# Order of the products in the expert loop and place of the first maxima units in a one-core language-model tower

**Profiler page.** One profiled execution on the slowest core, in us unless ns is written; L12 is line 12 of the kernel. 1 busy time (PEld: TensorE's weight loads), 2 busy tenths in 40 slices (PEclk: granted clock), 3 DMA queues, 4 the chain that ended last, 5 costly groups with the idle time before them and its releaser, 6 DMA issues.

```text
span 622.4 us, 10708 instructions
## 1 busy us (share of the span) xinstructions
PE 538.9 (87%) x3640; PEld 224.1 (36%) x3640; DVE 414.1 (67%) x802; ACT 305.6 (49%) x630; POOL 228.9 (37%) x236
## 2 busy tenths in 40 slices
PE   0289998998767979898999999999899989999996
PEld 0145555555322323243334333344333322332331
DVE  6457888888587879887886766865146458444443
ACT  2045555555312435555765776867643343434432
POOL 6776777740000000101010010010166655687774
PEclk9999999999956989899999999999999999999999
DMA  3410333333210001000000000000000000000000
GB/s 74 95 19 13 96 92 88 97 88 84 83 41 1 2 1 52 8 1 2 1 2 1 2 1 2 2 2 1 2 0 2 9 1 9 9 9 9 6 4 17
DMA packets 18791, 15.98 MB, mean 26 GB/s; under 512 B 10161, under 2 KB 15025, under 8 KB 18737
## 3 DMA queue, kind: packets, MB, share of 16 engines
q1 hardware_dynamic: 14896, 13.05, 7.6%
q0 software_dynamic: 3072, 2.14, 2.4%
q10 hardware_dynamic: 768, 0.10, 0.1%
HBM read 11.77 MB, written 3.41 MB: 24 GB/s over the span
## 4 chain that ended last, share of the span: by engine, by line
issue 56%; PE 20%; POOL 18%; DVE 3%; POOLq 2%; ACT 1%; DVEq 0%; ACTq 0%
PE ps L1447 11%; POOL emb L467 10%; PE ps L1460 7%; POOL embw L462 5%; POOL pexp L524 1%; DVE pexp L1108 1%; POOLq L505 1%; POOL rr L509 1%; PE ps L1467 1%; POOL h_all L511 1%; PE ps L1372 0%; ACT pexp L703 0%; PE ps L1382 0%; DVE tk L1039 0%; ACT hT L697 0%
## 5 line engine op out<-in xcount | busy, mean ns | idle before, releaser
L685 ACT ACTIVATE pexp<-ps 128x512 f32<-128x512 f32 (+3 forms) x320 | 155.8, 537 | 110.2 <-PE ps L1309 53.8
L934 DVE TENSOR_REDUCE mxc<-ps 128x1 f32<-128x512 f32 (+3 forms) x280 | 173.9, 670 | 53.3 <-PE ps L1278 34.5
L1278 PE MATMUL ps<-Ks,Qs 96*128 96x512 bf16 (+3 forms) x320 | 108.9, 368 | 16.2 <-DVE mxc L934 13.4
L1309 PE MATMUL ps<-Qs,Ks 99*128 99x512 bf16 (+3 forms) x320 | 108.5, 356 | 5.1 <-ACT pexp L685 3.7
L1108 DVE TENSOR_TENSOR pexp<-pexp,ps 128x512 f32<-128x512 f32 x88 | 60.5, 687 | 77.3 <-POOL pexp L524 54.3
L499 POOL TENSOR_SCALAR var<-var 128x4 f32<-128x4 f32 x8 | 1.5, 193 | 292.3 <-DVE var L979 292.3
L703 ACT ACTIVATE pexp<-ps 128x512 f32<-128x512 f32 x88 | 52.3, 597 | 89.6 <-PE ps L1447 86.3
L1447 PE MATMUL ps<-products,w 64*128 64x512 f32 x352 | 93.8, 631 | 2.0 <-DVE pexp L1108 2.0
L1324 PE MATMUL ps<-pexp,Vn 128*32 128x512 f32 (+3 forms) x640 | 77.6, 558 | 1.2 <-ACT hT L643 0.7
L467 POOL DMA_INDIRECT emb<-table,rows x64 | 63.4, 990 | 19.5 <-issue 19.5
L524 POOL TENSOR_TENSOR pexp<-pexp,rp 128x512 f32<-128x512 f32 x44 | 55.6, 1274 | 36.1 <-ACT pexp L703 27.1
(11 more groups left out here) (182 smaller groups left out, 609.6 us busy)
## 6 DMA issues: line engine op xcount, KB each, us to landing
Qs<-qk_parts SPq DMA_DIRECT2D x48, 64.0 KB
qk_parts<-qkp SPq DMA_DIRECT2D x8, 288.0 KB, 2.5
csb<-cos SPq DMA_DIRECT2D x8, 192.0 KB, 2.8
csb<-sin SPq DMA_DIRECT2D x8, 192.0 KB, 2.9
Ks<-qk_parts SPq DMA_DIRECT2D x48, 32.0 KB
emb<-table,rows POOLq DMA_INDIRECT x64
out<-fin SPq DMA_DIRECT2D x8, 128.0 KB, 1.9
w<-w SPq DMA_DIRECT2D x2, 352.0 KB, 5.4
```

The source lines that it names most:

```text
L685: a.activation(pexp[:, g % 2, h, off:], score_bank(g, h)[:, off:], ACT.Exp, scale=float(HD) ** -0.5).then_inc(exp_ok, 1)
L934: v.tensor_reduce(mxc[:, h:h + together, t, c], unit_bank(u)[:, 0:together * w].rearrange("p (h s) -> p h s", s=w), AX, ALU.max).then_inc( ...
L1278: last_mm = mm(dst, Qs[0:KSC, BLOCKS[j], h + i, t * P:(t + 1) * P], Ks[0:KSC, j // BPS * BPS + c, (h + i) // 2, 0:w], start=True, stop=(c ...
L1309: last = mm(dst[:, off:], Ks[:, i // BPS * BPS + s // TPB, h // 2, s % TPB * P:(s % TPB + 1) * P], Qs[:, BLOCKS[i], h, off:], start=True, ...
```

**Timings so far.**

| what | value |
|---|---|
| median of 3 runs | 624.43 us (624.06 to 626.44) |
| profiled execution, its own time | 624.18 us |
| its span in the profile | 622.4 us |
| PE (TensorE) busy | 538.9 us, 87% |
| DVE (VectorE) busy | 414.1 us, 67% |
| ACT (ScalarE) busy | 305.6 us, 49% |
| POOL (GpSimd) busy | 228.9 us, 37% |

**Computes.**

```python
h = tok(x, shared_embedding, hash_weights)        # 2 x 2048 tokens, C = 64, two hashed rows a token
r = layernorm(h)                                  # linear attention, 8 heads, causal, no softmax
h = h + einsum('bhtu,hij,buj->bti', tril(einsum('bti,hij,buj->bhtu', r, Q, r)), E, r)
x = layernorm(h)
# softmax attention, NH = 4 heads of 16, NKV = 2, rope, causal
x = x + (softmax(mask(rope(q) @ rope(k).T / 4)) @ v) @ wo.T      # q, k, v from rmsnorm(x)
flat = rmsnorm(x)
weights = top2(softmax(flat @ router_w.T))                       # 8 experts, normalised
for e in range(8):
    out += weights[:, e:e+1] * ((silu(flat @ w1[e].T) * (flat @ w3[e].T)) @ w2[e].T)
return h + x + out
```

**Modification.** In the experts VectorE multiplies silu by the second bank into a ring of three tiles (`hu`, on the memory of `emb`), and GpSimd then multiplies by the shares into one of six tiles; gates wait for VectorE's product instead of the last one; the downs are grouped in twos within a block and taken about one pair later; the last down of a block is split into two matmuls, the copy of a finished block moves by a tile, and several events move by a tile. At the end of the linear blocks eight of the eleven first maxima units stand inside and right behind the last block, the sums that split q and k of the last two blocks and the last block's input normalisation are on GpSimd (with a power in place of ScalarE's root), twelve later units instead of eight stand before the first score, and a row of maxima is brought by one DMA instead of three.

```diff
-        SLOTS = NH
+        hh_tiles = [pexp[:, 1, s, :] for s in range(NH)] + [pexp[:, 0, s, :] for s in (2, 3)]
+        HU, SLOTS = RING, len(hh_tiles)
-        EARLY = 8
+        EARLY = 12
+        FROM_CHUNKS = (2, 4, 6, 8)
-                give(u, (6, 7, 4, 5)[u % 4] if u < U_END[0] else (3, 4, 5)[u % 3])
+                give(u, u % 2 if u < FROM_CHUNKS[2] else u % 4 if u < U_END[0] else (3, 4, 5)[u % 3])
...
# GpSimd
+            def last_input(n): ...      # mean, two powers, hn and x_all of the last block
+            last_sum(NBLK - 2); last_high(NBLK - 2); last_middle(NBLK - 2)
             for q in range(NBLK * NKT):
-                pool.wait_ge(sg_ok, at(q))
+                pool.wait_ge(hu_ok, at(q))
                 pool.wait_ge(shares_ok, at(n))
-                wait(pool, hh_ok, at(q - 2))
-                tt(sgs[:, q % 2, :], sg[:, q % 2, :], share_tiles[n], ALU.mult).then_inc(sgs_ok, 1)
+                wait(pool, w2_done, at(q - SLOTS))
+                tt(hh_tiles[q % SLOTS], hu[:, q % HU, :], share_tiles[n], ALU.mult).then_inc(hh_ok, 1)
...
# ScalarE
-            post_roots(NBLK - 1)
-                for g in range(3):
-                    act.dma_start(Qs[KSC + g:KSC + g + 1, ...], mrow[g * NH * TPB:(g + 1) * NH * TPB, :])
+                act.dma_start(Qs[KSC:KROWS, BLOCKS[j], :, :]..., mrow[:, :]).then_inc(m_in, 16)
-                wait(act, sgs_ok, at(q - 2))
+                wait(act, hu_ok, at(q - 2))
-                if j == 2 and n:
+                if n and j == 3 - n % 2:
                     finish_copy(n - 1)
...
# VectorE
+                else:
+                    maxima(0, FROM_CHUNKS[0])
                 if n:
                     post_rotate(n - 1)
-            rest_of_high(NBLK - 2)
+            maxima(FROM_CHUNKS[0], FROM_CHUNKS[2])
             post_add(NBLK - 1)
             post_mean(NBLK - 1)
-            post_center(NBLK - 1)
-            maxima(0, 3)
-            rest_of_middle(NBLK - 2)
-            maxima(3, U_END[0])
+            maxima(FROM_CHUNKS[2], FROM_CHUNKS[3])
+            maxima(FROM_CHUNKS[3], U_END[0])
             maxima(U_END[0], U_END[0] + EARLY)
...
                 dve.wait_ge(gu_ps, at(q))
-                dve.wait_ge(sgs_ok, at(q))
-                wait(dve, w2_done, at(q - SLOTS))
-                v.tensor_tensor(hh[:, q % SLOTS, :], sgs[:, q % 2, :], bank[2 * (q % GATES) + 1], ALU.mult).then_inc(hh_ok, 1)
+                dve.wait_ge(sg_ok, at(q))
+                wait(dve, hh_ok, at(q - HU))
+                v.tensor_tensor(hu[:, q % HU, :], sg[:, q % 2, :], bank[2 * (q % GATES) + 1], ALU.mult).then_inc(hu_ok, 1)
...
# TensorE, linear blocks
                 if n:
                     qk_products(n - 1)
+                if n == NBLK - 1:
+                    max_units(0, FROM_CHUNKS[0])
                 first_states(n, 1)
                 if n:
                     v_products(n - 1)
+                if n == NBLK - 1:
+                    max_units(FROM_CHUNKS[0], FROM_CHUNKS[1])
                 second_states(n, 1)
                 from_chunk(n, 1)
...
+            max_units(FROM_CHUNKS[1], FROM_CHUNKS[2])
             output(NBLK - 1)
+            max_units(FROM_CHUNKS[2], FROM_CHUNKS[3])
             turn_output(NBLK - 1)
+            max_units(FROM_CHUNKS[3], U_END[0])
...
+            row(0)
             pe.wait_ge(on_ok, at(NBLK - 1))
-            max_units(0, U_END[0])
-            row(0)
             max_units(U_END[0], U_END[0] + EARLY)
# TensorE, experts
-                wait(pe, hh_ok, at(q - GATES))
+                wait(pe, hu_ok, at(q - GATES))
...
-                ready = first - (first > 0 and (first - 1) % NKT == 0)
-                for q in range(downs, ready):
-                    down(q)
-                downs = ready
+                while DOWNS[done][-1] < first - 1:
+                    for q in DOWNS[done]:
+                        down(q)
+                    done += 1
```

More of the change, by code:

```diff
@@ L158, in program @@
         spread = [hn[:, :, :], t2[:, :, :, :].rearrange("p t s c -> p t (s c)")]
-        sg, sgs, hh = pexp[:, 0, 0:2, :], pexp[:, 0, 2:4, :], pexp[:, 1, :, :]
-        SLOTS = NH
+        sg = pexp[:, 0, 0:2, :]
+        hu = emb[:, :, :, :, :].rearrange("p r t s c -> p r (t s c)")
+        hh_tiles = [pexp[:, 1, s, :] for s in range(NH)] + [pexp[:, 0, s, :] for s in (2, 3)]
+        HU, SLOTS = RING, len(hh_tiles)
         GATES = 3
@@ L163, in program @@
         attn_in = sem("attn_in")
-        masks_ok = sem("masks_ok")
+        masks_ok, last_x_ok = sem("masks_ok"), sem("last_x_ok")
         wqkv_ok, late_ok, late_in, wo_zero = sem("wqkv_ok"), sem("late_ok"), sem("late_in"), sem("wo_zero")
@@ L196, in program @@
         shares_ps, shares_ok = sem("shares_ps"), sem("shares_ok")
-        gu_ps, sg_ok, sgs_ok, hh_ok, w2_done = sem("gu_ps"), sem("sg_ok"), sem("sgs_ok"), sem("hh_ok"), sem("w2_done")
+        gu_ps, sg_ok, hu_ok, hh_ok, w2_done = sem("gu_ps"), sem("sg_ok"), sem("hu_ok"), sem("hh_ok"), sem("w2_done")
         eT_ok, en_ps, fin_ok = sem("eT_ok"), sem("en_ps"), sem("fin_ok")
@@ L304, in program @@
         EVENTS = {e: [[] for _ in range(len(STEPS) + FLUSH)] for e in ("pe", "act", "dve", "pool")}
-        LAST_BLOCK_EVENTS = [("last_input", {"dve": 0}), ("last_turn", {"pe": 1, "act": 2}),
-                             ("last_qk", {"pe": 3, "dve": 4}), ("last_rotated", {"pe": 4, "dve": 5}), ("last_high", {"act": 6, "dve": 7}),
-                             ("last_v", {"pe": 5, "act": 6}), ("last_middle", {"act": 8, "dve": 9})]
+        LAST_BLOCK_EVENTS = [("last_input", {"pool": 0}), ("last_turn", {"pe": 1, "act": 2}),
+                             ("last_qk", {"pe": 3, "dve": 4}), ("last_rotated", {"pe": 4, "dve": 5, "pool": 5}), ("last_high", {"act": 6, "pool": 7}),
+                             ("last_v", {"pe": 5, "act": 6}), ("last_middle", {"act": 8, "pool": 9})]
         bank6_steps = set()
@@ L375, in beside @@
                 TILE_EVENTS[engine][g].append((name, i))
-        beside("norm", 7, pe=1, dve=0)
+        beside("norm", 7, pe=1, dve=1)
         for i, turn_at, product_at in ((6, 3, 4), (7, 6, 8)):
@@ L380, in program @@
             beside("y_product", i, pe=product_at)
-            beside("y_sum", i, dve=product_at - 1)
+            beside("y_sum", i, dve=product_at)
             beside("root", i, pool=product_at)
-            beside("x_norm", i, dve=product_at + 2)
+            beside("x_norm", i, dve=product_at + 3)
         for i, turn_at, product_at in ((5, 10, 12), (6, 14, 18), (7, 20, 22)):
@@ L394, in program @@
         for n in range(1, NBLK):
-            beside("finish", n - 1, pe=n * NKT + FINISH_AT, dve=n * NKT + FINISH_AT - 1)
+            beside("finish", n - 1, pe=n * NKT + FINISH_AT, dve=n * NKT + FINISH_AT)
         @block.sync
@@ L511, in x_norm, with last_input, last_sum, last_high @@
                 tt(h, x, h, ALU.add).then_inc(xh_ok, 1)
-            does = {"x_norm": x_norm, "root": root}
+            def last_input(n):
+                block = slice(n * TPB, (n + 1) * TPB)
+                pool.wait_ge(squared, at(n))
+                nc.gpsimd.tensor_scalar(st[:, 3, :], st[:, 3, :], 1.0 / C, None, ALU.mult)
+                nc.gpsimd.tensor_scalar(st[:, 5, :], st[:, 4, :], float(C) ** -3, EPS_LN, ALU.mult, ALU.add)
+                nc.gpsimd.tensor_scalar(st[:, 6, :], st[:, 4, :], (1.0 + EPS_RMS) * float(C) ** -3, EPS_RMS * EPS_LN, ALU.mult, ALU.add)
+                pool.drain()
+                tt(xc[:, :, :], h_all[:, block, :], bcast(st[:, 3, :], C), ALU.add)
+                tt(st[:, 5:7, :], st[:, 5:7, :], mhalf[:, :].unsqueeze(2).to_broadcast([P, 2, TPB]), ALU.pow)
+                pool.drain()
+                wait(pool, hT_ps, at(n - 1))
+                tt(hn[:, :, :].rearrange("p t (s c) -> p t s c", s=2), xc[:, :, :].unsqueeze(2).to_broadcast([P, TPB, 2, C]),
+                   st[:, 6, :].unsqueeze(2).unsqueeze(3).to_broadcast([P, TPB, 2, C]), ALU.mult).then_inc(hn_ok, 1)
+                tt(x_all[:, block, :], xc[:, :, :], bcast(st[:, 5, :], C), ALU.mult).then_inc(last_x_ok, 1)
+            def last_sum(n):
+                pool.wait_ge(rope_ok, at(n, 2, 2))
+                tt(rp[:, 0, :], rp[:, 1, :], rp[:, 2, :], ALU.add).then_inc(sum_ok, 1)
+            def last_high(n):
+                pool.wait_ge(hi_ok, at(n))
+                tt(rp[:, 3, :], rp[:, 0, :], qkp[:, 0, :], ALU.subtract).then_inc(r1_ok, 1)
+            def last_middle(n):
+                pool.wait_ge(mid_ok, at(n))
+                tt(qkp[:, 2, :], rp[:, 3, :], qkp[:, 1, :], ALU.subtract).then_inc(parts_ok, 1)
+            does = {"x_norm": x_norm, "root": root, "last_input": last_input, "last_rotated": last_sum,
+                    "last_high": last_high, "last_middle": last_middle}
+            last_sum(NBLK - 2)
+            last_high(NBLK - 2)
+            last_middle(NBLK - 2)
+            pool.drain()
             for found in EVENTS["pool"]:
@@ L626, in _ @@
```

(110 more changed lines are left out.)

**Forecast.** The prediction took VectorE to limit the passage and a wait chain through ScalarE, GpSimd and VectorE to hold up the experts. It summed 624.4 - 5 (passage) - 11 (experts) + 1 (tail) = 609.5 us, range 602 to 616.

**Effect.** Run time went down by 3.4%.

The kernel after takes 603.12 us (median of 4 runs, 600.09 to 605.33) against 624.24 us (4 runs, 622.89 to 626.44); the ratio is 0.9655, with a 95% interval from 0.9594 to 0.9716. The profiled execution took 601.03 us, its span is 599.3 us.

What follows compares the result with a forecast made beforehand.

Steps and rivals of the forecast that it cites:

- The experts, 11 us less 1 for the tail: Expert part: VectorE's product first frees banks without GpSimd, gaining about 11 us, with 1 us given back at the end.
- the tail: End of the experts: one more down waits there and gives a little back, counted as 1 us.
- the first 12 pairs: Experts, the 12 pairs of tiles before the router's top two: 2 us gained, besides 1 us at the start.
- the stretch of the router's top two: Experts, the VectorE stretch of the router's top two: 2 to 3 us gained.
- the pairs behind it: Experts, 521 to 611 us, 26 pairs at 3.4 us each: 6 us gained from waiting of 0.2 to 0.25 us a pair.
- The floor: Experts: a pair of gates and a pair of downs running back to back start again after 2.93 us.
- With VectorE first, the bank is free without GpSimd: Experts: a bank no longer waits for GpSimd, whose 2.5 us a pair fits below 2.93 us.
- The passage, 5 us: From the last linear block to attention, VectorE is the limit; 5 us gained there are kept to the end.
- GpSimd's share: Passage: sums and normalisation moved to GpSimd take roughly 3 us.
- The units inside the last block: Passage: up to eight of eleven first maxima units use idle time of the last linear block, about 0.6 us of VectorE each.
- The first score 5 to 6 us earlier: Start of attention: the first score, released at 180.84 us by the row's DMA before, comes 5 to 6 us earlier.
- The way to the other side: Experts: GpSimd, last hop, stretches to 1.95 us; 88 tiles take 172 us, kernel about 628 us; slower by over 0.5%: 0.03.

**Why the prediction was right in its range and not in all of its steps.**

The change made the kernel 21 us faster (624.24 to 603.12 us); 609.5 us with 602 to 616 us had been forecast. The main cause has two halves of about the same size. In the experts, from the norm of the seventh block (the division at the end of its attention) to the end, 174.5 us became 162.6 us, because GpSimd's product was taken out of the loop that frees the gates' banks and, at the same time, the downs that now wait for GpSimd were put a pair later. Ahead of them, from the last mask of the linear blocks to that norm, 292.9 us became 281.3 us, mostly because work left VectorE while its work was on the path and ScalarE issued one DMA a row instead of three.

The forecast gain was 15 us, the measured one 21 us. The median lies 1.1 us inside the range, and two of the four executions (600.09 and 601.03 us) lie below it. That it held was in part luck: the size of the experts' term was right although half of what brings it was not credited, and the term of the passage was less than half of what came.

**The experts, 11 us less 1 for the tail.** The size was nearly right: 11.9 us in the traces. Where it came was forecast less well. Counted by the start of ScalarE's silu of the tiles 0, 24, 32 and 84 of 88, the first 12 pairs gained 5.0 us (2 expected, and 1 at the start, where silu comes no earlier), the stretch of the router's top two 0.8 us (2 to 3 expected), the pairs behind it 5.8 us (6 expected), and the tail 0.3 us, where a loss of 1 us was expected. The floor, read from a pair of before that ran back to back in 2.93 us, became the rule in the later blocks.

**"With VectorE first, the bank is free without GpSimd"** was half of the mechanism, and the step that failed is that the order was credited with all of it while the later downs appeared only as a cost at the tail. With the new order, but downs and copy as before, norm to end took 174.3 us; with late downs but the old order 172.6 us; only both gave 162.6 us. That TensorE's weight loads wait in two places, at the downs and at the gates, stood already in the waits of the kernel before, from 500 to 612 us (engine, line, what it waited for: us, times, longest):

```profile
PEld ps L1460 <- DVE pexp L1108: 16.4, 17, 2.4
...
PEld ps L1447 <- DVE pexp L1108: 14.2, 24, 1.3
```

By the order of the program, VectorE first shortens only the way to the gates' bank; the way to the down still holds both products. GpSimd's product of 1.27 us did not vanish. In the old order it stands before VectorE and so before a bank is free (VectorE waited 33.8 us for it with late downs, from 500 to 600 us). In the new order with soon downs it stands before the down, and TensorE, whose program has the down before the next gates, waits there too: 21.2 us in 26 waits from 500 to 600 us, against 11.1 us in 14 from 500 to 590 us with the change. These waits are of weight loads, which overlap the products, so they tell where TensorE stood and not how many us it lost. Between the tiles 32 and 84 the new order alone took 88.2 us, late downs alone 86.1 us and both 83.1 us, against 88.9 us before.

**The passage, 5 us.** Too small by more than half: 11.6 us in the traces, and 9 to 13 us by the medians (21.1 us less the experts' 11.9 us; 624 to 610 us with the passage alone, whose own runs of before had 623.58 us). Three terms were mis-sized or missing. GpSimd's share was put at 3 us of VectorE's time; with it given back, mask to norm grew by 5.3 us over the mean of five executions with the changed passage (by 4.1 us over the profile of the change), close to the 5.8 us that its six products of 0.69 us and 1.7 us of normalisation take on VectorE. The single DMA was not in the sum at all: with three DMAs and eight early units attention took 2.7 us more from the fifth row of maxima on, where each row held ScalarE's next exponential back by 1.05 us. The units inside the last block, on which the estimate rested, are worth 1 to 2 us in the trace and nothing in the median (601.82 us without them), as they delay the last block's output products by 1.3 us.

**"The first score 5 to 6 us earlier"** was wrong as well: it came 1.75 us earlier, and the row of maxima that was to come 5 us earlier was turned 2.7 us earlier. Twelve units stand before the first score now, and the lead showed not there but where the work in VectorE's queue would have been done: 5.1 us at the second row of maxima, 8.7 us at the third. These are single executions, and part of the 11.6 us may be chance: two executions of one program differ by up to 2.6 us between mask and norm.

**The way to the other side** was GpSimd slowed from 1.25 us to 1.95 us. Its products took 1.29 us with the later blocks' shares and 1.34 us with the first ones (means of 44 and 44 over the whole execution; 1.27 us for both before), so two of them stayed below a pair's 2.93 us.

Not settled: how much of the passage belongs to the order of the row and the score, which was not tried by itself. The three parts that were undone (GpSimd's share, the units in the block, the twelve units with the single DMA) cost 5.3, 2.1 and 3.5 us over the mean of five executions of the changed passage (280.1 us from mask to norm), together 10.9 us of the 11.5 us between that mean and the mean of two executions of before (291.6 us). Each of the three is one execution, so with a scatter of 2.6 us the sum can agree by chance. In the experts the split last down, the events moved by a tile and the room for six tiles were not tried apart either.

**What to carry to other kernels.**

When a slow engine is taken out of one loop, look for the loop it enters: its latency must be given to a consumer far enough behind, or the engine that consumes it, running its program in order, stands as before. Here reordering alone was worth 0.2 us and later downs alone 1.9 us, and both together 11.9 us, so such parts are tried together and then apart. Read the waits of the kernel before for every place where the engine stands, not only for the one that the change removes. While one engine's work is on the path, count the busy time that leaves it, not the event that comes next; and count the issue of DMAs among the work of an engine that computes.

**What the runs showed of the hardware.**

Some of VectorE's operations with both operands in SBUF were stretched while GpSimd worked; its products with one operand in PSUM were not. The square L1011 takes 0.42 us as a rule (shortest 0.424, median 0.426, longest 1.937 us of 8); its longest began while GpSimd ran three products, in the timeline of the kernel after:

```profile
446.29 3.79 POOL L560 TENSOR_TENSOR pexp<-emb,rp 128x512 f32<-128x512 f32 x3
```

```profile
447.32 0.69 DVE L1140 TENSOR_TENSOR emb<-pexp,ps 128x512 f32<-128x512 f32 x1 [0.90 <-ACT pexp L737]
447.92 0.42 DVE L1009 TENSOR_TENSOR x_all<-x_all,ps 128x256 f32<-128x256 f32 x1
448.43 1.94 DVE L1011 TENSOR_TENSOR sq<-x_all 128x256 f32<-128x256 f32 x1
```

L1140 and L1009 read PSUM and keep their 0.69 and 0.42 us; L1011 ends at 450.37 us, 0.29 us behind GpSimd's end at 450.08 us. The Trainium skill, page "SBUF — State Buffer", section "SBUF: two separate sides", says that a VectorE operation with two SBUF inputs and a GpSimd operation that reads SBUF exclude each other from one shared pair of ports, for the whole instruction. The trace agrees in that the square ends only behind GpSimd's last product; that 0.29 us is less than the 0.42 us that it takes otherwise is not explained. VectorE's product of the experts, with its second operand in PSUM, took 0.67 to 0.69 us in all 88 tiles, with GpSimd at work beside it.

TensorE's granted clock was low while it waited for VectorE: 0.70 on average (a mixture of the levels of 1.2 and 2.4 GHz) from 165 to 190 us of the kernel after, with 18.19 us busy of 25, and 0.99 from 501 to 588 us with 86.61 of 87. In the same 25 us it had been 0.73 before, so it did not rise there; from 190 to 240 us, where TensorE was busy 45.32 us instead of 42.07, it rose from 0.86 to 0.95. The kernel with the experts alone, which has the passage of before, had 0.90 in that stretch, so part of this is chance.

What such chance costs is shown by two executions with the same expert part, the change and the kernel with eight early units and three DMAs. These are the same four instructions of the gates, 67.2 us behind the norm, first in the change:

```profile
503.91 1.13 PE L1484 MATMUL ps<-products,w 64*128 64x512 f32 x4 [0.39 <-DVE emb L1140]
```

```profile
510.22 2.08 PE L1485 MATMUL ps<-products,w 64*128 64x512 f32 x4 [1.66 <-DVE emb L1141]
```

In the 6 us up to 1.5 us behind the start of these instructions the granted clock was 0.73 in the change and 0.87 in the other; in the next 5 us it was 1.00 in the change and 0.82 in the other. In the change it was low a few us sooner, on products behind which TensorE waited for VectorE anyway; in the other it was low where nothing waited, and norm to end was 164.2 us instead of 162.6. Earlier on, the two executions whose last mask came at 159.4 us had a granted clock of 0.74 from 40 to 60 us, behind 20 us in which TensorE was busy for 11.3 us; the change had 1.00 there, behind 11.0 us busy, and its mask at 155.4 us.
